# Film products over 128 contraction rows, 63 of them zeros, in place of 65 rows

## The diff under test

The contraction of the film products is made 128 rows long. `aT` gets 128 rows in place of 65, and the products read all 128 rows of `aT` and of `vwb`, which had 128 rows before. Rows 65 to 127 of both are set to zero once, by two memsets of VectorE at the start of the stage (rows 64 to 127 are cleared; row 64 is written later, by the bias loads in `vwb` and by ScalarE's copy in `aT`). The second memset tells SP through a new semaphore `rows_zeroed`, and SP waits for it ahead of the two mask loads, and so ahead of the bias loads. The copy of ScalarE into `aT` still writes 65 rows. Nothing else is edited, and the number of products, weight loads and copies stays.

```diff
-        am, aT = sc.sb("am", [P, NC, G + 1]), sc.sb("aT", [G + 1, S])
+        am, aT = sc.sb("am", [P, NC, G + 1]), sc.sb("aT", [P, S])
...
+        pad_set = sc.sem("rows_zeroed")
...
                 context(0)
+                sp.wait_ge(pad_set, 1)
                 sp.dma_start(cm8[:], d["mask_BxS2_bf1"].to_broadcast([P, B * G])).then_inc(w_in, 16)
...
-                        mmul(R[(1 + f) % 4][:], aT[:, c * P:(c + 1) * P], vwb[0:G + 1, u % 2, h * 2 * D:(h + 1) * 2 * D],
+                        mmul(R[(1 + f) % 4][:], aT[:, c * P:(c + 1) * P], vwb[:, u % 2, h * 2 * D:(h + 1) * 2 * D],
                              start=True, stop=True).then_inc(f_done, 1)
...
-                    F(aT[:], R[0][0:G + 1], ACT.Copy).then_inc(at_out, 1)
+                    F(aT[0:G + 1], R[0][0:G + 1], ACT.Copy).then_inc(at_out, 1)
...
                 V.memset(kbd[:], 0.0)
+                V.memset(aT[G:P], 0.0)
+                V.memset(vwb[G:P], 0.0).then_inc(pad_set, 1)
                 V.memset(am[:, :, G:G + 1], 1.0)
```

## The computation

```python
topv, topi = jax.lax.top_k(scores, K_TOP)
...
attn_mean = attn.mean(axis=1)                       # T x G
V = x_vision @ Wv                                   # G x D
c_t = jnp.einsum('btg,bgd->btd', attn_mean, V)
...
scale_in, shift_in = jnp.split(c_t @ W_film_in + b_film_in, 2, axis=-1)
x = x * (1.0 + mod_gate * scale_in) + mod_gate * shift_in
y = s4d(x, log_dt, A_re, A_im, C_re, C_im, D_skip)
scale_out, shift_out = jnp.split(c_t @ W_film_out + b_film_out, 2, axis=-1)
y = y * (1.0 + mod_gate * scale_out) + mod_gate * shift_out
xt = x_text + y
h = layernorm(xt, g_ffn, b_ffn)
h = jax.nn.gelu(h @ W1 + b1, approximate=False) @ W2 + b2
```

## The kernel as it stood

| | |
|---|---|
| median of three runs | 2219.74 us (2207.99 to 2228.75) |
| the profiled execution's own time | 2221.19 us |
| its span, first to last instruction | 2219.5 us |
| TensorE busy | 1766.6 us, 80% of the span |
| VectorE busy | 1513.3 us, 68% |
| ScalarE busy | 728.9 us, 33% |
| GpSimd busy | 566.0 us, 26% |
| mean granted clock of TensorE | 0.776 of 2.4 GHz |
| film products (L1537), busy | 110.5 us in 128 rows of the trace |

### Profiler output for the unedited kernel

The page is one execution under the profiler, slowest core; times in us unless marked ns, Lnnn a source line. Parts: engine busy times, 40 slices in busy tenths (PEclk is TensorE's granted clock), DMA queues, the critical chain, the costliest instruction groups (busy, mean ns, idle before and its releaser), DMA issues. The chain is left out here.

```text
span 2219.5 us, 30469 instructions
## 1 busy us (share of the span) xinstructions
PE 1766.6 (80%) x9645; PEld 1340.2 (60%) x9646; DVE 1513.3 (68%) x4487; ACT 728.9 (33%) x1393; POOL 566.0 (26%) x438
## 2 busy tenths in 40 slices
PE   5898543999899656878367799999998855899997
PEld 3566443998888523444224366456645545799996
DVE  5766497778888358898586688788776424355655
ACT  4444492333332122222122233533352221223332
POOL 1222102343444135534100212121212200122221
PEclk9776655788877667777666698889887875799998
DMA  6533333212212120000030000000000031556562
GB/s 177 155 105 94 125 142 126 48 39 52 46 39 44 56 76 29 29 29 19 10 109 1 1 2 10 11 2 10 10 10 0 10 117 59 184 192 202 185 202 60
DMA packets 188407, 156.44 MB, mean 70 GB/s; under 512 B 109873, under 2 KB 165364, under 8 KB 186906
## 3 DMA queue, kind: packets, MB, share of 16 engines
q1 hardware_dynamic: 180762, 133.27, 20.3%
q0 software_dynamic: 7552, 22.03, 3.3%
HBM read 123.28 MB, written 41.42 MB: 74 GB/s over the span
## 5 line engine op out<-in xcount | busy, mean ns | idle before, releaser
L2259 ACT ACTIVATE expert_hT<-expert_h_bank,expert_b1s 128x128 f32<-128x128 f32 x320 | 91.4, 369 | 193.0 <-PE expert_h_bank L2231 193.0
L2231 PE MATMUL expert_h_bank<-expert_xT,expert_w1s 128*128 128x128 f32 x1280 | 152.5, 278 | 0.0
L2231 PEld LDWEIGHTS expert_h_bank<-expert_xT,expert_w1s 128*128 128x128 f32 x1280 | 148.3, 194 | 1.1
L2243 PE MATMUL expert_o_bank<-cross_w_all,expert_hT 128*128 x640 | 144.6, 379 | 0.0
L1558 PE MATMUL dec_r_bank<-dec_xfT,dec_w 128*128 128x512 f32 x256 | 129.6, 670 | 5.5 <-ACT dec_xfT L1700 5.5
L2243 PEld LDWEIGHTS expert_o_bank<-cross_w_all,expert_hT 128*128 128x128 f32 x640 | 118.6, 190 | 14.5
L1537 PE MATMUL dec_r_bank<-dec_vwb,dec_aT 65*128 65x512 f32 x128 | 110.5, 1055 | 20.9 <-ACT dec_aT L1680 20.9
L1581 PE MATMUL dec_o_bank<-dec_w,dec_hid 128*128 128x256 f32 x512 | 111.9, 379 | 0.8 <-ACT dec_hid L1706 0.8
L348 DVE SCALAR_TENSOR_TENSOR qkv_conv<-qkv_pre,qkv_taps,qkv_conv 128x512 f32<-128x512 f32 x144 | 96.3, 740 | 15.1 <-ACT qkv_conv L307 15.0
L1581 PEld LDWEIGHTS dec_o_bank<-dec_w,dec_hid 128*128 128x128 f32 x512 | 97.2, 190 | 14.8 <-ACT dec_hid L1706 1.6
L250 PE MATMUL qkv_mm_bank<-qkv_xt,qkv_w 128*128 128x512 f32 x192 | 94.9, 654 | 13.0 <-DMA qkv_xt<-in_x_T 11.7
(11 more groups left out here) (446 smaller groups left out, 4385.3 us busy)
## 6 DMA issues: line engine op xcount, KB each, us to landing
expert_w1s<-in_L_ffn_W SPq DMA_DIRECT2D x40, 1024.0 KB, 5.5
toeplitz<-in_fir_pad SPq DMA_DIRECT2D x8, 1024.0 KB, 12.7
qk_T<-qkv_act POOLq DMA_DIRECT2D x32, 256.0 KB, 5.1
long_toep<-toeplitz SPq DMA_DIRECT2D x8, 1024.0 KB, 4.8
delta_kq<-qk_T SPq DMA_DIRECT2D x32, 256.0 KB, 3.3
cross_w_all<-in_L_ffn_W SPq DMA_DIRECT2D x8, 1024.0 KB, 10.7
expert_b2s<-in_L_ffn_b SPq DMA_DIRECT2D x40, 128.0 KB, 2.9
qkv_xt<-in_x_T SPq DMA_DIRECT2D x8, 512.0 KB, 4.7
```

The source lines that it names most:

```text
L2231: mm = nc.tensor.matmul(hb[par][i][:, m * P:(m + 1) * P], w1s[:, slot, k, f:f + P], xT[:, par, k], start=(k == 0), stop=(k == KD - 1))
L2243: mm = nc.tensor.matmul(ob[par][:, 0:D], hT[:, par, k], w2f[:, bass.ds(e * (HT * D) + k * D, D)], start=(k == 0), stop=(k == HT - 1))
L2259: ins = nc.scalar.activation(hT[:, par, f], hb[par][i][:, m * P:(m + 1) * P], ACT.Gelu, bias=b1s[:, slot, f:f + 1])
```

## Measured

New time over old: 0.9724, so faster.

The changed kernel takes 2158.86 us (median of four runs, 2151.66 to 2166.02) against 2221.86 us for the kernel before (four runs, 2207.99 to 2228.75): a ratio of 0.9724, with a 95% interval of 0.9658 to 0.979. A second series on one chip, six runs against eleven of the kernel before, gives 2159.7 against 2211.77 us, 0.9762 (0.9712 to 0.9812). The forecast was 2170 us, 50 us less.

What follows compares the result with a forecast made beforehand. TensorE was taken to set each step, its film at half clock. Seven steps (-48 us), the first film (-4.55) and memsets (+2.7) sum to -49.9: 2170 us against a median of 2219.74, range 2148 to 2196.

Steps and rivals of the forecast that it cites:

- TensorE sets the step, and the film is at half clock: Decoder step: TensorE busy 69.3 of 73.8 us, others wait; 12.02 us of the film run at half clock.
- Film, turn, feed-forward part: Seven steps: 9.35, 2.2 and 14.0 us, so 25.55 in place of 32.4, 48 us less in all.
- The first film: The film without a feed-forward part behind it: from 13.9 to 9.35 us, 4.55 less, counted in full.
- The setup: Start of the stage: two VectorE memsets ahead of the statistics delay ScalarE's first instruction, 2.7 us more.
- VectorE's waits: Waits for root (5.02 us) and transform (4.80) shrink by 3.9 and 2.8, stay above zero; TensorE still sets the step.
- the lower bound: Clock high from the film's start, memsets free: 7.9 us saved a step, 1.3 us of late ScalarE copies counted; 2158 us.
- Rival 1: Clock rises in the film, falls again at the turn, so the feed-forward part starts low: 2185 us; chance 0.12.
- Rival 2: Rows of zeros are no work to the clock, the film stays low, only memsets remain: 2222.4 us; chance 0.08.
- Rival 3: Row number changes nothing; what comes ahead of the film or its bank waits keeps it low: 2222.4 us; chance 0.05.
- So the clock takes rows that are used: TensorE's clock follows the array rows a product uses, whatever they hold; the point on which the forecast rested.
- the mix stage as witness: Mix stage: clock low while products of 128 and 32 rows alternate, 1.00 in the 128-row products said to follow.

Runs made afterwards that it cites:

- e1_setup_only: The changed kernel with its memsets and SP's wait, but film products over 65 rows as before; 2207.75 us beside 2201.94 for the kernel before, decoder stage 700.84 us.
- e6_fill128: The changed kernel with two overwritten products over 128 rows ahead of each film; 0.9734 of the kernel before, decoder stage 633.68 us.
- e11_ones: The changed kernel with ones in place of zeros in rows 65 to 127 of the film's moving operand; decoder stage 647.07 us.
- e5_fill65: The kernel before (65 rows) with two overwritten products over 128 rows in the wait ahead of each film; 0.9751 of before, decoder stage 638.20 us.
- e2_rows96: The changed kernel with film products over 96 rows in place of 128; the clock rises in the film, no total time is given.
- e4_up65: The changed kernel with feed-forward products over 65 of each 128 rows, the others left out of the sum; decoder stage 661.81 us.
- e8_mean_first65: The kernel before (65 rows) with ScalarE's copy of the turned weights ahead of its norm of y; 0.9834 of before, decoder stage 656.51 us.

## Looking back

### Why the prediction was right, and where it was not

- **TensorE sets the step, and the film is at half clock**: right. A step went from 73.8 to 66.96 us with TensorE's savings.
- **Film, turn, feed-forward part**: 25.55 us were given, 24.95 in the mean were measured. The film took 8.75 to 10.11 us (9.35 given), the turn from its end on 1.8 to 1.9 (2.2 given), and the feed-forward part 13.84 (14.0 given). The clock is low for a few microseconds and rises, as under L1558; that two of the seven films begin high and fall was not foreseen, and made no difference to the sum.
- **The first film**: its way to forward fell from 19.34 to 14.90 us, 4.44 (4.55 given).
- **The setup**: 2.88 us (2.7 given), and `e1_setup_only` has 2.2 for the stage.
- **VectorE's waits**: 1.1 and 2.0 us were to be left, 1.2 and 1.0 are; the second was mis-sized by half, which cost nothing, since it stayed above zero.
- **ScalarE**: the lower bound allowed 10.5 us from film to feed-forward part at a high clock, 1.3 of them for late copies. With the clock high throughout (`e6_fill128`) it was 8.88, so that term was not there.
- **The number**: the profiled stage lost 52.8 us for a sum of 49.9. The first series gained 61 to 63 us, the second 52. What lies outside the stage comes from no edited line; between the two profiles it is nearly all in the delta stage, 16.4 us.
- **Rival 1** (the clock falls again at the turn): no. All seven feed-forward parts ran at 1.00.
- **Rival 2** (zeros are no work): no, by the result and by `e11_ones`.
- **Rival 3** (something ahead of the film is the reason): half of it is so. What makes the clock fall lies ahead of the film: films over 128 rows lose it too, and with that stretch filled, 65 rows run at 1.00 (`e5_fill65`). What keeps it low through the film is the number of rows.
- **The step that missed**: "So the clock takes rows that are used", as I put it, was read as a matter of the film alone, with the mix stage as witness. The trace of before already spoke against that witness, whose clock rises inside the alternation, and `e2_rows96` took it away. `e4_up65` and `e5_fill65` showed a second condition: rows matter for a clock that is low, and 65 of them are enough to hold one that is high. The film of the earlier trace rows, which starts at 1.00 and falls after 1.02 us, looked like evidence for the opposite; the small products and waits of the stretch ahead of it had come just before.

The Trainium skill, page "TensorE: Matmul & The Clock Gate" (Part 1), says that activity releases the throttle. The runs narrow this down: in `e4_up65` the last feed-forward part keeps TensorE busy for 27.67 us over 65 rows and the clock stays at 1.2 GHz, while over 96 rows or more it rises within each film. By the Trainium skill, section "Why this matters for your kernels" of the same page, a product over 32 rows takes as long as one over 128. At one clock the runs agree, for 65 rows (14.00 us for the feed-forward part over 65 and over 128 rows), and across the two levels they do not (27.67 us over 65 rows).

### What to carry to other kernels

Where the trace shows a busy TensorE at half clock, look at two things: what the engine did ahead of the fall (here small products, transposes and two waits), and how much of the array the products use that should raise the clock again. Rows of zeros cost no time at either level and can be what raises it; filling the wait ahead, so that the clock never falls, gained as much in the stage here without them. After either, ask which engine sets the step next: here VectorE was one microsecond away.

### What was not expected of the hardware

- A contraction over 65 rows holds the higher clock (14.00 us for the 16 products of a feed-forward part, at 1.00) but does not raise the lower one (27.67 us for the same 16); over 96 rows it rises.
- The delta stage, which no edit touches, takes 382 to 399 us from one execution to the next, at granted clocks of 0.77 to 0.80.
- Two films with the same products and the same wait of 0.68 us ahead of them can find the clock at different levels (`e8_mean_first65`, at 1391.02 and 1592.65 us). No run here shows what decides it.
